# The focal attention layer as one stream of head steps, with the first softmax's sum taken by TensorE

### Which function is being tuned?

```python
def _L0_attn_b_ref(x, Wqkv, bqkv, Wproj, bproj, focal_alpha, focal_gamma):
    qkv = (x @ Wqkv.T + bqkv).reshape(b, n, 3, H, HD).transpose(2, 0, 3, 1, 4)
    q, k, v = (qkv[0], qkv[1], qkv[2])
    attn = jnp.einsum('bhqd,bhkd->bhqk', q, k) * SCALE
    attn = jax.nn.softmax(attn, axis=-1)
    attn = jnp.power(attn, focal_gamma[0]) * focal_alpha[0]
    attn = attn / (attn.sum(axis=-1, keepdims=True) + 1e-06)
    out = jnp.einsum('bhqk,bhkd->bhqd', attn, v)
    return out.transpose(0, 2, 1, 3).reshape(b, n, c) @ Wproj.T + bproj
...
x = x + _L0_attn_b_ref(_layernorm(x, axis=-1), ...)
```

### What does the change do?

The batch bodies and the loop become one unrolled stream of steps, one head per step; second scores stand nine heads behind the first, and the other jobs are placed by step number. TensorE alternates the matmuls of the two kinds of scores. ScalarE no longer takes an exponential of the first scores; it takes a second exponential, unscaled, of the second scores into `foc_plain`. The weighting is done for four heads at once, alternating over their strips, and then as many matmuls again multiply `foc_plain` by `unit`, whose only nonzero column adds the plain sums as a tenth row of the same output. That row goes to the power gamma on GpSimd. ScalarE copies the finished sums `foc_oT` out of the bank, where VectorE did. For every four heads TensorE runs six bfloat16 matmuls of 512 columns into the same bank, whose result is not used. First scores have three banks instead of two, and `foc_prob` four times as many buffers.

```diff
+        spare = c.sb("foc_spare", [P, CH], BF16)
         nmax_high = c.sb("foc_nmax_high", [P, HPB, TPB], F32R)
         nmax_wide = c.sb("foc_nmax_wide", [P, TPB, NBLK, HPB, ROWS])
-        z1, zpow = c.sb("foc_z1", [P, 2, HEADS, TPB]), c.sb("foc_zpow", [P, 2, HEADS, TPB])
-        junk = c.sb("foc_junk", [P, 2, TPB, N])
-        prob = [c.sb(f"foc_prob{i}", [P, TPB, N]) for i in range(2)]
+        zpow = c.sb("foc_zpow", [P, 2, TPB, HEADS])
+        unit = c.sb("foc_unit", [P, ROWS])
+        plain = [c.sb(f"foc_plain{i}", [P, TPB, N]) for i in range(2 * HPB)]
+        prob = [c.sb(f"foc_prob{i}", [P, TPB, N]) for i in range(2 * HPB)]
         oT = [c.sb(f"foc_oT{i}", [P, N]) for i in range(2)]
-        o = c.sb("foc_o", [P, TPB, HEADS, VC])
+        o = c.sb("foc_o", [P, 2, TPB, HEADS, VC + 1])
...
-        s1_bank, s2_bank = (lambda h: c.bank[h % 2]), (lambda h: c.bank[2 + h % 2])
-        o_bank, proj_bank = (lambda blk: c.bank[4 + blk % 2]), c.bank[6]
+        s1_bank, s2_bank = (lambda g: c.bank[(0, 1, 5)[g % 3]]), (lambda g: c.bank[2 + g % 2])
+        o_bank, proj_bank = c.bank[4], c.bank[6]
...
+        def at(step, first, every, count):
+            i = (step - first) // every
+            return range(i, i + 1) if (step - first) % every == 0 and 0 <= i < count else ()
+        projections = lambda step: at(step, -16, HEADS, B)
+        spreads = lambda step: at(step, -7, HPB, BLOCKS)
+        value_projections = lambda step: at(step, 4, HEADS, B)
+        nmax_turns = lambda step: at(step, 6, HPB, BLOCKS)
+        sums = lambda step: at(step, 15, HPB, BLOCKS)
+        o_turns = lambda step: at(step, 20, HPB, BLOCKS)
+        out_turns = lambda step: at(step, 47, HEADS, B)
+        outputs = lambda step: at(step, 51, HEADS, B)
...
+            def take_bank(name, free):
+                if uses[name]:
+                    pe.wait_ge(free, uses[name])
+                uses[name] += 1
...
+            def scores(g1, g2):
+                work = []
+                if 0 <= g1 < HEADS_ALL:
+                    if g1 % HPB == 0:
+                        pe.wait_ge(qk_ready, g1 // HPB + 1)
+                    if g1 >= 3:
+                        pe.wait_ge(max_done, g1 - 2)
+                    n, blk, r = g1 // HEADS, g1 % HEADS // HPB, (g1 % HPB) * ROWS
+                    work.append((s1_bank(g1), q1[n % 2], k1[n % 2], blk, r, s1_done))
+                if 0 <= g2 < HEADS_ALL:
+                    if g2 % HPB == 0:
+                        pe.wait_ge(q2_ready, g2 // HPB + 1)
+                    if g2 >= 2:
+                        pe.wait_ge(prob_ready, g2 - 1)
+                    n, blk, r = g2 // HEADS, g2 % HEADS // HPB, (g2 % HPB) * ROWS
+                    work.append((s2_bank(g2), k1[n % 2], q2, blk, r, s2_done))
                 for t in range(TPB):
-                    ins = pe.matmul(s1_bank(h)[:, t * N:(t + 1) * N], q1[n % 2][r:r + ROWS, blk, t * P:(t + 1) * P],
-                                    k1[n % 2][r:r + ROWS, blk, :], start=True, stop=True)
-                ins.then_inc(s1_done, 1)
...
+            def weigh(m):
+                n, blk = m // NBLK, m % NBLK
+                if blk == 0:
+                    pe.wait_ge(v_ready, n + 1)
+                if m >= 1:
+                    pe.wait_ge(oT_ready, m)
+                pe.wait_ge(prob_ready, (m + 1) * HPB)
...
+                        pe.matmul(o_bank[r:r + ROWS, 0:N], v[n % 2][:, t, h, :], prob[h % (2 * HPB)][:, t, :],
+                                  start=(t == 0), stop=False)
                 for t in range(TPB):
-                    ins = pe.matmul(o_bank(blk)[r:r + ROWS, 0:N], v[n % 2][:, t, h, :], prob[h % 2][:, t, :],
-                                    start=(t == 0), stop=(t == TPB - 1))
+                    for h in range(blk * HPB, (blk + 1) * HPB):
+                        r = (h % HPB) * ROWS
+                        ins = pe.matmul(o_bank[r:r + ROWS, 0:N], unit[:, :], plain[h % (2 * HPB)][:, t, :],
+                                        start=False, stop=(t == TPB - 1))
                 ins.then_inc(av_done, 1)
...
+            def keep_busy(m):
+                if m >= 0:
+                    pe.wait_ge(oT_ready, m + 1)
+                for _ in range(3):
+                    pe.matmul(o_bank[:, :], spare[:, 0:P], spare[:, :], start=True, stop=True)
+            for step in STEPS:
+                if 0 <= step - LAG < HEADS_ALL and step % HPB in (2, 3):
+                    keep_busy((step - 18) // HPB)
+                scores(step, step - LAG)
+                for kind, when in ((weigh, sums), (turn_nmax, nmax_turns), (turn_o, o_turns), (turn_out, out_turns),
+                                   (output, outputs), (project, projections), (project_v, value_projections),
+                                   (spread, spreads)):
+                    for i in when(step):
+                        kind(i)
...
-            def body(b, it):
-                for h in range(HEADS):
-                    if 0 <= b < B:
-                        act.wait_ge(s2_done, nth(it, b, HEADS, h))
-                        act.wait_ge(av_done, nth(it, b, HEADS, h))
-                        act.activation(prob[h % 2][:, :, :].rearrange("p t n -> p (t n)"), s2_bank(h)[:, :], ACT.Exp,
-                                       scale=gamma[:, 0:1]).then_inc(prob_ready, 1)
-                    if 0 <= b + 1 < B:
-                        par = (b + 1) % 2
-                        act.wait_ge(max_done, nth(it, b + 1, HEADS, h))
-                        act.wait_ge(e1_done, nth(it, b + 1, HEADS, h))
-                        for t in range(TPB):
-                            ins = act.activation(junk[:, h % 2, t, :], s1_bank(h)[:, t * N:(t + 1) * N], ACT.Exp,
-                                                 bias=nmax[:, par, h, t:t + 1], accum_out=z1[:, par, h, t:t + 1])
-                        ins.then_inc(e1_done, 1)
-            bodies(act, body)
+            for step in STEPS:
+                g = step - LAG
+                if 0 <= g < HEADS_ALL:
+                    act.wait_ge(s2_done, g + 1)
+                    if g % HPB == 0 and g >= 2 * HPB:
+                        act.wait_ge(av_done, g // HPB - 1)
+                    act.activation(prob[g % (2 * HPB)][:, :, :].rearrange("p t n -> p (t n)"), s2_bank(g)[:, :], ACT.Exp,
+                                   scale=gamma[:, 0:1])
+                    act.activation(plain[g % (2 * HPB)][:, :, :].rearrange("p t n -> p (t n)"), s2_bank(g)[:, :],
+                                   ACT.Exp).then_inc(prob_ready, 1)
+                for m in sums(step - 1):
+                    act.wait_ge(av_done, m + 1)
+                    if m >= 2:
+                        act.wait_ge(o_turned, m - 1)
+                    act.activation(oT[m % 2][:, :], o_bank[:, 0:N], ACT.Copy).then_inc(oT_ready, 1)
...
-            def body(b, it):
-                if 0 <= b < B:
-                    pool.wait_ge(e1_done, nth(it, b, HEADS, HEADS - 1) + 2)
-                    pool.tensor_tensor(zpow[:, b % 2, :, :], z1[:, b % 2, :, :],
-                                       bcast(gamma[:, 0:1].to_broadcast([P, HEADS]), 2, TPB), ALU.pow).then_inc(zpow_ready, 1)
-                if 0 <= b + 2 < B:
...
+                    pool.tensor_scalar(high[:, n % 2, :, :], raw[:, n % 2, :, :], 1.0, 1.0, ALU.mult, ALU.mult).then_inc(high_done, 1)
+                for n in at(step, 36, HEADS, B):
+                    pool.wait_ge(o_ready, (n + 1) * NBLK)
+                    pool.tensor_tensor(zpow[:, n % 2, :, :], o[:, n % 2, :, :, VC],
+                                       bcast(gamma[:, 0:1].to_broadcast([P, TPB]), 2, HEADS), ALU.pow).then_inc(zpow_ready, 1)
...
+            def maximum(g):
+                dve.wait_ge(s1_done, g + 1)
+                dve.tensor_reduce(nmax[:, g // HEADS % 2, g % HEADS, :],
+                                  s1_bank(g)[:, :].rearrange("p (t n) -> p t n", t=TPB), AX.X,
+                                  ALU.max, negate=True).then_inc(max_done, 1)
...
+            def take_o(m):
+                dve.wait_ge(o_turned, m + 1)
+                blk = m % NBLK
                 for t in range(TPB):
-                    src = right[:, t * P:(t + 1) * P].rearrange("p (h r) -> p h r", r=ROWS)[:, :, 0:VC]
-                    ins = dve.tensor_copy(o[:, t, blk * HPB:(blk + 1) * HPB, :], src)
-                link(ins, it)
...
+            def normalise(n):
+                mine = o[:, n % 2, :, :, :]
+                link(dve.tensor_scalar(den[:, :, :], mine[:, :, :, HD], alpha[:, 0:1], None, ALU.mult))
+                dve.wait_ge(zpow_ready, n + 1)
+                link(dve.scalar_tensor_tensor(den[:, :, :], zpow[:, n % 2, :, :], 1e-6,
+                                              den[:, :, :], ALU.mult, ALU.add))
+                link(dve.reciprocal(rz[:, :, :], den[:, :, :]))
                 dve.scalar_tensor_tensor(out[:, :, :].rearrange("p t (h d) -> p (t h) d", d=HD),
```

(257 more changed lines are left out.)

65 lines of the change are left out of this document (15 added, 50 removed).

### What does the profiler show before the change?

How to read it: one execution, slowest core, us unless ns; L and a number is a source line. 1 busy time by engine, 2 the same in 40 slices (tenths; PEclk the granted TensorE clock), 3 DMA queues, 4 the chain that set the end, 5 groups by cost and what they waited for, 6 DMA issues and landing times. The chain is left out here.

```text
span 1414.2 us, 21991 instructions
## 1 busy us (share of the span) xinstructions
PE 1119.9 (79%) x6014; PEld 761.2 (54%) x6015; DVE 734.8 (52%) x2363; ACT 684.1 (48%) x1978; POOL 482.8 (34%) x622
## 2 busy tenths in 40 slices
PE   5648992699999999339983687839999999996784
PEld 2526771455555554327762555625666666664563
DVE  5682226546666653662226773255555555565622
ACT  4323441357777775114432433326666766661431
POOL 0007762111111111027750046623333333333573
PEclk9668996559999999559995869959999999996897
DMA  4401113000000000401112021120000000002113
GB/s 135 157 1 47 50 43 110 0 1 1 1 0 0 0 1 0 157 15 49 48 46 61 33 102 39 47 97 1 1 2 1 1 1 1 1 1 105 45 51 84
DMA packets 42375, 54.40 MB, mean 38 GB/s; under 512 B 7072, under 2 KB 36224, under 8 KB 41136
## 3 DMA queue, kind: packets, MB, share of 16 engines
q1 hardware_dynamic: 34096, 36.54, 7.7%
q0 software_dynamic: 8192, 16.79, 4.6%
HBM read 39.65 MB, written 13.66 MB: 38 GB/s over the span
## 5 line engine op out<-in xcount | busy, mean ns | idle before, releaser
L914 DVE TENSOR_TENSOR moe_hidden<-bank,moe_silu 128x352 f32<-128x352 f32 (+1 forms) x128 | 62.4, 487 | 251.4 <-ACT moe_silu L780 251.4
L1646 POOL TENSOR_SCALAR rel_prob<-rel_prob,rel_rz 128x256 f32<-128x256 f32 x256 | 119.2, 478 | 208.0 <-DVE rel_rz L1792 207.9
L715 PE MATMUL bank<-moe_wu,moe_xgT 128*128 x512 | 176.0, 468 | 1.0 <-DVE moe_hidden L914 0.9
L615 POOL DMA_INDIRECT moe_xg<-moe_tokens,moe_source x128 | 125.5, 981 | 150.1 <-DVE moe_source L897 112.3
L1753 ACT ACTIVATE rel_prob<-rel_prob,rel_nmax 128x256 f32<-128x256 f32 x256 | 127.1, 499 | 86.3 <-DVE rel_nmax L1785 86.3
L621 POOL DMA_INDIRECT moe_results<-moe_y,moe_target x128 | 125.7, 982 | 73.3 <-DVE moe_y L920 55.6
L1296 PE MATMUL bank<-foc_prob,foc_v 128*32 128x256 f32 x512 | 138.0, 397 | 1.7 <-ACT foc_prob L1369 1.7
L1450 DVE TENSOR_REDUCE foc_nmax<-bank 128x2 f32<-128x512 f32 x128 | 88.5, 691 | 92.7 <-PE bank L1265 88.2
L248 PE MATMUL bank<-identity,stream_n 128*128 128x128 f32 x128 | 34.5, 430 | 127.5 <-DVE stream_n L207 73.8
L1376 ACT ACTIVATE foc_junk<-bank,foc_nmax 128x256 f32<-128x256 f32 x256 | 118.3, 470 | 34.3 <-DVE foc_nmax L1450 33.8
L1785 DVE CUSTOM_DVE_ANT_0 rel_prob<-bank,rel_bias 128x256 f32<-128x256 f32 x256 | 93.3, 421 | 57.3 <-PE bank L1697 57.3
(11 more groups left out here) (304 smaller groups left out, 2295.1 us busy)
## 6 DMA issues: line engine op xcount, KB each, us to landing
moe_back<-moe_results SPq DMA_DIRECT2D x24, 256.0 KB, 4.2
moe_wu<-in_ffn_up SPq DMA_DIRECT2D x2, 2816.0 KB, 10.2
moe_wu<-in_ffn_up SPq DMA_DIRECT2D x2, 2048.0 KB, 8.3
rel_flip<-rel_table SPq DMA_DIRECT2D x1, 3072.0 KB, 10.3
moe_wd<-in_ffn_down SPq DMA_DIRECT2D x2, 1536.0 KB, 14.5
moe_tokens<-stream_n SPq DMA_DIRECT2D x8, 256.0 KB, 8.4
moe_xg<-moe_tokens,moe_source POOLq DMA_INDIRECT x128, 2.6
moe_results<-moe_y,moe_target POOLq DMA_INDIRECT x128, 2.3
```

The costliest lines, as they stand in the source:

```text
L615: pool.indirect_dma_start(xg[k % UNROLL][:, :], None, tokens.ap(), bass.IndirectOffsetOnAxis(ap=source[:, k:k + 1], axis=0)).then_inc(gath ...
L715: ins = pe.matmul(c.bank[2 * half + t % 2][:, 0:F], xgT[t % 2][:, :], w, start=True, stop=True)
L1646: ins = pool.tensor_scalar(part, part, rz[:, k % PRING, j, t:t + 1], 1.0, ALU.mult, ALU.mult)
```

### How long did it take before?

| | |
|---|---|
| median of three runs | 1421.26 us (1417.22 to 1429.24) |
| profiled execution | 1416.0 us, span 1414.2 us |
| mean granted TensorE clock | 0.87 |
| busy over the whole span | PE 1119.9, DVE 734.8, ACT 684.1, POOL 482.8 us |
| first maximum of the focal layer | at 264.10 us |
| first and last weighting matmul (L1296) | start at 294.6 and 564.7 us |

### What happened to the run time?

The kernel now needs 1.8% more time.

The changed kernel takes 1443.34 us (median of four runs, 1441.25 to 1445.65) against 1421.62 us for the kernel before in the same comparison. The ratio is 1.018, with a 95% interval of 1.012 to 1.023. It is slower by 22 us where 1365 us was forecast.

The account below looks back on a forecast made before the run. TensorE was taken to bound the focal layer. 128 heads from 2.11 to 1.75 us save 46 us, pipeline filling 15 more, the last power minus 6: together 55, near 1365 us, range 1335 to 1402.

Parts of the forecast that it names:

- TensorE needs about 7.0 us of work for four heads, 1.75 a head: TensorE in the focal layer: 8.5 us of terms for four heads, overlapping by some 18%, give 7.0 us.
- the forecast had 55: Focal layer's total saving in us: 46 from 128 faster heads, 15 from pipeline filling, minus 6 for the last power.
- the prediction's sum: TensorE, four heads: weighting 2.5, scores 1.8, spreads 1.1, turns 0.8, projections and outputs 0.8, unused matmuls 1.4; stated as 8.5 us.
- Four column strips overlap, at 0.08 us a record: Weighting on TensorE: 32 records over four strips for four heads take 2.5 us instead of 3.8.
- Filling the pipeline is halved, which saves 15 us: Start of the focal layer: filling took 30 us; a lag of nine heads halves it, saving 15.
- The last power moves into the tail and costs 6 us: End of the focal layer: the last batch's power, 5.4 us and so far hidden, becomes exposed, minus 6.
- TensorE stays ahead of the others, and busy enough for its clock: Focal layer's steady part: TensorE's 1.75 us a head exceeds ScalarE's 1.48, VectorE near 1.3; TensorE keeps its clock.
- The way of being slower that the prediction named, strips that don't overlap: Weighting without strip overlap: 7.6 us for four heads, 2.8 a head, near 1500 us; any slowdown had chance 0.06.

### Why the prediction of 1365 us was wrong

The main cause of the 22 us is the order of work on VectorE against that on TensorE. In the new stream TensorE fills a shared bank in one step and wants it again in the next, but VectorE empties it only behind the next head's maximum, which itself needs that next step's scores. TensorE stops for 1.3 to 2.2 us, four times a batch, and its clock falls to half behind the stops or in the last of them. Emptying the banks ahead of the maximum, with no other edit, brought the kernel from 1443.3 to 1370.8 us, faster than the 1421.6 us of the kernel before. By the ratios to the kernel before that move is worth some 77 us: 47 (give or take 14) for the stops and 30 (give or take 10) for the clock. A run with the old order on VectorE and the stops filled with unused matmuls, which gave the clock back and left the stops' length, separated the two (1416.1 us).

- TensorE needs about 7.0 us of work for four heads, 1.75 a head: right for the work. Once the stops were gone a head took 1.79 us, for 1.65 of which TensorE was busy, where the kernel before took 2.15. The layer's last addition to the stream came 51 us earlier (519.2 instead of 570.4 us) where the forecast had 55, and the kernel took 1370.8 us against the 1365 forecast. The terms of the prediction's sum add to 8.4 us and not 8.5, which changes nothing.
- Four column strips overlap, at 0.08 us a record: right in kind, and a little too careful. Sixteen records took 1.07 us, 0.067 each; in the old order one took 0.24. That is a factor of 3.5. The Trainium skill, "TensorE: Matmul & The Clock Gate", section "Measured speedup vs the span model", lists a speedup of 2.38 for three column tiles with 512 moving columns; the trace agrees that column tiles run side by side, here with four of them in float32.
- Filling the pipeline is halved, which saves 15 us: too large. From the first maximum to the first exponential with gamma it is 17.3 us (259.0 to 276.3) where it was 27.5 (264.1 to 291.6), a gain of 10. To the first weighting, which now waits for four heads, nothing was gained: 30.9 us (259.0 to 289.9) against 30.5 (264.1 to 294.6), and 23.9 us with the banks emptied first. On the other side the first maximum came 5.1 us earlier, which the sum did not have.
- The last power moves into the tail and costs 6 us: about right, it is 7.7. From the last weighting to the last addition to the stream it is 13.4 us (580.4 to 593.8) where it was 5.7 (564.7 to 570.4).
- TensorE stays ahead of the others, and busy enough for its clock: this is the step that failed. The sum counted work per head as if TensorE could always go on. It left out that one bank takes the projections, spreads and values, and another all four kinds of transposes and outputs, each released by VectorE. The old order had these round trips too, but they were hidden: waits for releases came to 2.1 us in 200. Each of its steps held one head's weighting, about 0.95 us, behind the scores, and the next user of a bank stood three steps behind a projection of queries and keys, and two behind a projection of values or an output. In the new order it stands one step behind, three steps of four have no weighting, so some 0.45 us of scores are all that lies between, and in 340 us the four long kinds of stop came to 41 us. With the banks emptied first these four came to 10.6 us. That the wider spacing is what hid the round trips before is read from the two orders; no run tests it.
- The prediction's sum left the clock at 1.00, which was the second part of the same error. It was 0.83 from 330 to 530 us. TensorE stood still for all of 406 to 408 us, and from about 408.8 the clock was at half. The Trainium skill, "TensorE: Matmul & The Clock Gate", describes under "A second HAM failure mode: psum-queue depth-cycling" short idle times between groups of matmuls that make the clock swing between its two levels; the trace agrees, with 0.71 and 0.50 in the two stretches of 2 us behind that stop.
- The way of being slower that the prediction named, strips that don't overlap, did not happen. The range of 1335 to 1402 us had no place for stalls, which the diff would have shown: the user of a bank at step s and its release behind the maximum of step s + 1.

That the unused matmuls were what made it slower is not borne out. Without them the changed kernel took 1450.2 us, with a clock of 0.59. They cost 28 us only where the stops are gone: 1370.8 us with them, 1342.6 without.

What exactly the clock reacts to stays open. With about as many unused matmuls added outside the stops as filled them in the other run (24 and 26 a batch) it rose from 0.83 to 0.91, while filling the stops brought it to 1.00. So busy time elsewhere counts as well as the idle stretch itself, and no run here takes the two apart fully.

### What carries over to other kernels?

When a pipeline is rearranged, list for each shared bank who fills it, who empties it, and what stands on the emptying engine between; if that includes work that depends on the filling engine's next step, the two engines wait for each other in turn. Emptying work goes ahead of new work that depends on the producer. A sum of durations shows the bound only if no such round trip is longer than the work that hides it; here round trips that no work hid cost 47 us, and the lower clock 30 more. Unused matmuls should be tried again after every change of the waits: the same ones were neutral with the stops and cost 28 us without them.

### What was not expected of the hardware?

Two stops of 1.3 and 2.2 us within 5.1 us (402.9 to 408.0 us, with 1.7 us of work between them) were followed by the half clock, while 11% of idle time in pieces of at most 0.8 us kept a mean clock of 0.98 over 160 us. And twice the number of weighting matmuls took 0.65 us a head (51.7 us for 80) instead of 1.04 (96.5 us for 93), though part of the time ran at the half clock.
